# Other orders on ScalarE and VectorE where a Strassen-Winograd FFN enters its first pair and its down product

### What does this kernel compute?

```python
result = einsum('bsd,od->bso', x, base_weight) + base_bias
z = result + lora_out
a = einsum('bsh,oh->bso', z, gate_w * (gate_su @ gate_sv))
b = einsum('bsh,oh->bso', z, up_w * (up_su @ up_sv))
d = silu(a) * b
x = x + einsum('bsh,oh->bso', d, down_w * (down_su @ down_sv))
```

### Which lines change?

On ScalarE, the first pair's copy s1 is issued ahead of the last two of the 14 z blocks (in the diff's loop, ahead of n = 12 and 13), and it waits for 10 split z blocks, not all 14; VectorE's u2 of the first pair takes over the wait for all 14. In the last pair, the second and third down block are split on both engines ahead of the SiLU of s1 (ScalarE) and ahead of c12 (VectorE). The last pair's two hidden sums go from the end of the pair into down, behind the split of the fourth block.

```diff
@@ scalar: unit_stage
-                for n in range(6, len(ZORD)):
+                for n in range(6, 12):
+                    z_high(g, n)
+                act.wait_ge(prod_done, 14 * PAIRS * g + 2)
+                act.wait_ge(z_split, 14 * g + 10)
+                act.activation(s1[:], BA[:], ACT.Copy).then_inc(s1_made, 1)
+                for n in range(12, len(ZORD)):
                     z_high(g, n)
@@ scalar: pair
-                act.wait_ge(prod_done, 14 * n + 2)
-                act.wait_ge(z_split, 14 * (g + 1))
-                wait(act, mul_done, 4 * n - 1)
-                act.activation(s1[:], BA[:], ACT.Copy).then_inc(s1_made, 1)
                 if p:
+                    act.wait_ge(prod_done, 14 * n + 2)
+                    act.wait_ge(mul_done, 4 * n - 1)
+                    act.activation(s1[:], BA[:], ACT.Copy).then_inc(s1_made, 1)
...
+                if last:
+                    act_high(g, 1)
+                    act_high(g, 2)
                 act.wait_ge(c21_made, n + 1)
                 act.activation(s1[:, 0], s1[:, 0], ACT.Silu).then_inc(silu_done, 1)
-                if last:
-                    act_high(g, 1)
...
                 act.activation(u2[:, 0], u2[:, 0], ACT.Silu).then_inc(silu_done, 1)
-                if last:
-                    act_high(g, 2)
@@ vector: pair
                 dve.wait_ge(s1_made, n + 1)
+                if p == 0:
+                    dve.wait_ge(z_split, 14 * (g + 1))
                 wait(dve, mul_done, 4 * n)
                 dve.tensor_tensor(u2[:], s1[:], BB[:], ALU.add).then_inc(u2_made, 1)
...
                 if last:
                     act_low(g, 1)
+                    act_low(g, 2)
                 dve.wait_ge(prod_done, 14 * n + 14)
                 dve.wait_ge(c21_made, n + 1)
                 dve.tensor_tensor(u2[:], u2[:], BD[:], ALU.add).then_inc(c12_made, 1)
...
                 multiply(g, p, 3, 4, u2[:, 0], u2[:, 1])
-                hidden_sums(g, p)
-                if last:
-                    act_low(g, 2)
+                if not last:
+                    hidden_sums(g, p)
@@ vector: down
                 for i in range(STEPS):
                     if i + 3 < STEPS:
                         act_low(g, i + 3)
+                    if i == 0:
+                        hidden_sums(g, PAIRS - 1)
```

### Where does the old version spend its time?

The page is one execution under the profiler, slowest core; times in us unless marked ns, Lnnn a source line. Parts: engine busy times, 40 slices in busy tenths (PEclk is TensorE's granted clock), DMA queues, the critical chain, the costliest instruction groups (busy, mean ns, idle before and its releaser), DMA issues. The chain is left out here.

```text
span 1259.6 us, 15414 instructions
## 1 busy us (share of the span) xinstructions
PE 1184.5 (94%) x5664; PEld 991.3 (79%) x5664; DVE 930.1 (74%) x1475; ACT 503.4 (40%) x873; POOL 217.6 (17%) x221
## 2 busy tenths in 40 slices
PE   0889999999989999999999999999999999999997
PEld 0678888887778878887888778878887888888786
DVE  8776765764889999738777885677778838777875
ACT  1322222243544445535333452533335525343343
POOL 5044237100000035411000232200003500000000
PEclk9889999999999999999999999999999999999999
DMA  8667877763267678523333684133348631333563
GB/s 290 206 197 239 252 244 235 265 225 129 92 226 250 211 266 319 178 75 88 101 92 115 225 299 163 34 101 92 101 136 283 218 124 52 97 88 107 192 233 126
DMA packets 120110, 219.41 MB, mean 174 GB/s; under 512 B 11234, under 2 KB 61538, under 8 KB 114275
## 3 DMA queue, kind: packets, MB, share of 16 engines
q1 hardware_dynamic: 114658, 210.02, 51.3%
q0 software_dynamic: 5376, 8.40, 2.0%
HBM read 172.08 MB, written 46.30 MB: 173 GB/s over the span
## 5 line engine op out<-in xcount | busy, mean ns | idle before, releaser
L717 POOL DMA_INDIRECT low_raw<-in_lora_a,ia_u x96 | 102.6, 1069 | 556.3 <-DVE at_r L1027 311.2
L1546 PE MATMUL bank_a<-z_r,w_r 128*128 128x512 f32 x672 | 161.9, 390 | 4.6 <-ACT s L969 4.6
L1546 PE MATMUL bank_d<-z_r,w_r 128*128 128x512 f32 x672 | 161.5, 389 | 3.0 <-DVE u L1468 3.0
L1546 PE MATMUL bank_c<-z_r,w_r 128*128 128x512 f32 x672 | 161.8, 390 | 1.0 <-DVE u L1449 1.0
L1546 PEld LDWEIGHTS bank_a<-z_r,w_r 128*128 128x128 f32 x672 | 125.6, 188 | 31.9 <-issue 6.2
L1546 PEld LDWEIGHTS bank_d<-z_r,w_r 128*128 128x128 f32 x672 | 126.1, 188 | 29.6 <-issue 3.4
L1546 PEld LDWEIGHTS bank_c<-z_r,w_r 128*128 128x128 f32 x672 | 125.9, 188 | 28.4 <-issue 2.2
L1027 DVE TENSOR_TENSOR w_r<-w_r 128x512 fp32r<-128x512 f32 x196 | 131.1, 686 | 0.9 <-ACT w_r L760 0.9
L760 ACT ACTIVATE act_r<-act 128x512 fp32r<-128x512 f32 x140 | 86.7, 628 | 75.6 <-PE bank_a L1546 29.8
L1027 DVE TENSOR_TENSOR act_r<-act,act_r 128x512 fp32r<-128x512 f32 x140 | 96.1, 689 | 26.0 <-ACT act_r L760 24.8
L760 ACT ACTIVATE w_r<-w_r 128x512 fp32r<-128x512 f32 x196 | 110.9, 620 | 4.5 <-DMA w_r<-gate_up_scratch 4.5
(11 more groups left out here) (247 smaller groups left out, 1935.6 us busy)
## 6 DMA issues: line engine op xcount, KB each, us to landing
w_r<-gate_up_scratch SPq DMA_DIRECT2D x84, 512.0 KB, 3.7
wdn<-down_split_scratch SPq DMA_DIRECT2D x28, 1024.0 KB, 5.7
wdn<-down_split_scratch SPq DMA_DIRECT2D x28, 768.0 KB, 5.4
toep<-kernel_scratch SPq DMA_DIRECT2D x32, 512.0 KB, 4.3
xa<-in_x_t SPq DMA_DIRECT2D x8, 1024.0 KB, 9.5
x_scratch<-x1t SPq DMA_DIRECT2D x8, 1024.0 KB, 6.5
res<-x_scratch SPq DMA_DIRECT2D x8, 1024.0 KB, 5.6
out_x<-res SPq DMA_DIRECT2D x8, 1024.0 KB, 5.0
```

Of the source, the lines that this page charges most:

```text
L717: pool.indirect_dma_start(dst, None, t["lora_a"], bass.IndirectOffsetOnAxis(ap=ia_u[:, sample:sample + 1], axis=0)).then_inc(a_in if g els ...
L1546: last = pe.matmul(out, wk[a], xk[b], start=start and n == 0, stop=stop and n == total - 1, skip_group_check=more)
```

### What were the times without the change?

| what | value |
|---|---|
| median of 3 runs | 1263.0 us |
| profiled execution, its own time | 1261.47 us |
| its span | 1259.6 us |
| TensorE matmul busy | 1184.5 us (94%) |
| VectorE busy | 930.1 us (74%) |
| ScalarE busy | 503.4 us (40%) |
| mean granted clock | 0.989 |
| first down matmuls of groups 0 to 3 start at | 462.76, 702.20, 942.58, 1183.39 us |
| 12 matmuls in the chain of waits (a product, or two down steps) | 2.72 us |

### What was predicted before the run?

TensorE was taken to bound the kernel; 6.5 us (start of down) + 0.8 us (clock) + 1.6 us (first pair) = 8.9 us, less a little for later VectorE waits, gave 1255 us, range 1251 to 1259.5.

### Faster or slower?

Slower: a run takes 0.79% more time than it did.

The changed kernel takes 1273.47 us (median of 4 runs, 1272.05 to 1274.03), the kernel before 1262.51 us beside it: ratio 1.0079, 95% interval 1.0063 to 1.0094. It is slower by 11 us; the prediction was 1255 us. The profiled execution took 1274.03 us with a span of 1272.2 us (before 1261.47 and 1259.6).

What follows compares the result with a forecast made beforehand.

Steps and rivals of the forecast that it cites:

- the stall at the start of down: Start of down, group 3: splitting the third block earlier leaves about 0.5 us of stall and gains 2.0 us.
- the first copy: First pair: fifth product starts 1.2 us earlier, sixth waits for bank C; 0.4 us kept, 1.6 us in four groups.
- the clock: Group 2, after its wait in down: the stretch at granted clock 0.57 becomes less likely; 0.8 of 1.6 us counted.
- The step that failed: Down, groups 0 to 2: VectorE is fuller, part of the gain returns as later waits, leaving 1.5 us gained each.
- The strongest way to the other side: First twenty down steps: VectorE paces, moved sums and sixth product's wait cost the rest, clock drops 1.6 us: about 1264 us.

### Why was the prediction wrong?

**What was said of the stall at the start of down.** It forecast that splitting the third down block ahead of the last sums would save 2.0 us in the last group, with 0.5 us of stall left at the fifth step. Right: 0.49 us was left there, and the four groups' wait fell from 9.9 to 2.1 us, 7.8 us where four times 2.0 us was forecast.

**What was said of the first copy.** It forecast that the fifth product of a group's first pair would no longer wait for the copy s1 but the sixth would for its bank, keeping 0.4 us of 1.2 a group, 1.6 us in all. Right in kind and half in size: 4.6 us fell, 3.7 us came back, 0.9 us was kept. With the early copy alone the kernel took 1261.66 us against 1263.31 us, which is within the noise.

**What was said of the clock.** It credited 0.8 us for a half-clock stretch after a wait in one group that might go. It went, but three came, each with a new wait of about 6 us and worth 2.6 us.

**The step that failed** is "In groups 0 to 2 VectorE is fuller during down, and some of this comes back as later waits: 1.5 us each", which charged 0.5 us a group against the 2.0 us won. It took VectorE's own work for the only thing that could come back, and never followed the small waits of TensorE at step 19 of down (counted from 0; 1.8 us in all before the change) to their source. That source was not VectorE's load but a chain: GpSimd's gather of the next group's adapter rows, its landing, ScalarE's copy of them at step 15, and all down splits in program order behind. In place of 0.5 us a group, 5.4 us of waiting and 2.6 us of half clock came (16.3 and 7.7 us over three groups). As an estimate from the rows, the chain in its old length would not have done that: the gather's eight instructions took 5.7 us longer from the first to the last start (14.7 us in place of 9.05), and without these 5.7 us the waits of 6.3, 5.9 and 6.0 us at step 19 would be 0.6, 0.2 and 0.3 us, less than the 1.8 us in all before. So the forecast gain was there to be had (with the gather freed by a pause on VectorE the kernel took 1252.03 us), and what the prediction left out was the change in GpSimd's own time.

**The main cause of the outcome** is that the chain got longer, because VectorE shut GpSimd out. With the two blocks split early, TensorE and ScalarE run about 2 us further ahead in down; VectorE issues instructions with two SBUF inputs every 0.60 us, and GpSimd's indirect DMA, whose indices lie in SBUF, is shut out: its first instruction takes 4.76 us instead of 1.15, its sixth 2.76 instead of 0.95. The rows land 3.2 us later than before though the gather starts 2.4 us earlier; TensorE waits 6 us a group at step 19 and then runs at half clock. The runs show it from both sides. With one added VectorE wait in each of three groups at the start of the gather (1.10 us of standstill) the kernel took 1252.03 us, 21 us less than changed, and every instruction of those gathers but one (1.45 us) took 1.15 us or less. With those gathers left out it took 1248.52 us. With a single VectorE subtraction a group reading PSUM in place of SBUF the gather instruction beside it fell to 1.15 us with no standstill, and the kernel took 1265.7 us. With the copy alone there was no loss (1261.66 us), with the down part alone all of it (1274.37 us), and with the moved sums put back still all of it (1273.33 us), which leaves the early splits, by elimination.

The Trainium skill, "SBUF — State Buffer", section "Who interferes with whom", says that a VectorE instruction with two SBUF inputs contends with a GpSimd instruction that reads SBUF, and one with at most one SBUF input outside the 2-port modes does not. The traces agree: 4.76 us beside two-input subtractions, 1.15 us beside the one with a PSUM operand. That it is the read of the indices which is blocked fits this, and no run shows it by itself. The Trainium skill says in the section "Terms" of the same page that the port pair is held for the full instruction and that the loser blocks fully instead of sharing. The kernel before fits a wait for one instruction (1.15 us, ending 0.81 us behind the end of the one that ran when it started); in the changed kernel GpSimd waited past six more instructions.

**The strongest way to the other side**, as the prediction put it, was that VectorE paces the first twenty steps and that a clock drop falls on another wait, ending at 1264 us. With the gathers left out, TensorE waited for down splits only 2.1 us on bank A and 2.3 us on bank D, so VectorE's own work does not pace these steps. The place of the wait was right, the engine that held it up was not, and 1264 was 9.5 us short.

**What stays open.** Why the kernel before let the first gather instruction in at about 474.7 us, between VectorE instructions spaced by the same 0.60 us. One reading is that VectorE's next split then had its input only 0.3 us ahead, and 0.5 to 0.9 us ahead in the changed kernel, so that its instructions were always ready. It does not fit all rows: in the changed kernel the input of the instruction at 476.19 us was ready only at 476.17 us, and GpSimd still got in only behind the instruction before it, which began at 475.25 us. No run tried it by itself.

### What carries over to other kernels?

Before speeding up one place of a repeated stage, follow the next small waits of the same engine in that stage to their true source: an engine that is named as waited for but had been idle itself can hide an in-order wait for a DMA behind it, and the work moved can lengthen that wait. A gather with indirect DMAs can be held up where VectorE issues two-SBUF-input instructions back to back. Here a pause of 1.1 us where the gather starts freed nearly all of it (1252.03 us), while one instruction with a PSUM operand let in only one gather instruction (1265.72 us). And do not let ScalarE's stream stand in order behind its landing with work that TensorE needs soon.

### What did the runs show of the hardware?

- A 1.15 us indirect-DMA instruction of GpSimd grew to 4.76 us beside seven back-to-back VectorE tensor_tensor instructions of 128x512 float32 with both inputs in SBUF (2.76 and 3.30 us beside shorter runs), and ended 0.81 to 0.82 us behind the end of a VectorE instruction each time.
- The VectorE instructions beside it kept their 0.68 to 0.70 us; where the gather got in, some took 0.72 to 0.75 us. The price is almost wholly GpSimd's.
- The 4.76 and 3.30 us ended at a pause of VectorE (spacing 0.93 us and more in place of 0.60); the 2.76 us ended where the spacing was 0.61 to 0.63 us, and in the kernel before the gather got in at 0.60 us.
- TensorE waits of 5.9 to 6.3 us came with a stretch of 6.8 us at half clock in all three groups; the waits of 2.4 to 2.9 us at the start of down before the change were followed by one of 3.4 us in one group of four.
